# Unrolled steps, routing and the first layer two groups ahead, gates spread by transfers, scans of products

## The edit

All eight steps are written out, with no loop and no register. The gate products of layer 0 from group 2 on, and the low-rank and linear products of the last layer, become split products (`x_hi`, `x_lo`, `x2_hi`, `x2_lo` are new and made by ACT and POOL); those of groups 0 and 1, and the last layer of the last group, stay float32. x1 has three buffers: in step g the scans work on group g+2 and the routing on group g+1. The eight selection products per group go: one product with the identity turns the gates, ACT copies them out, a transfer stores them to device memory, and two transfers read them back to all 128 partitions (`gates_b`, 128 x 8 x 512 float32, two buffers). The logarithm of the forget gate and the exponentials go: one scan of products runs backward over the tokens (`scaling`), another forward (`carry`), and the sum of the scaled inputs stays a third. x1_hi is made by ACT, x1 by DVE from `x_carried`, which POOL makes. `keep_clock(8)` ahead of the last layer goes, `keep_clock(22)` becomes 16, and the eye, block mask and weights of the last layer are loaded later. The diff is cut to its added and unchanged lines; what they replace stands in the listing above.

```diff
...
+        x1 = [sb(f"x1_{p}", [128, N]) for p in range(3)]
+        x1_hi = [sb(f"x1_hi{p}", [128, N], F32R) for p in range(3)]
+        x1_lo = [sb(f"x1_lo{p}", [128, N], F32R) for p in range(3)]
...
+        gates_b = [sb(f"gates_b{p}", [128, E, N]) for p in range(2)]
...
+        GATE_OUT = (bank[0], bank[1], bank[2])
+        PAIRS = ((bank[3], bank[4]), (bank[5], bank[0]), (bank[1], bank[2]), (bank[3], bank[4]))
+        UP = (bank[0], bank[1], bank[2], bank[4], bank[5], bank[0], bank[1], bank[2])
...
+            def spread_gates(a):
+                sp.wait_ge(gate_T_ready, a + 1)
+                sp.dma_start(gate_rows[a].rearrange("(k t) -> k t", t=S), gate_T[:]).then_inc(gate_stored, 16)
+                sp.wait_ge(gate_stored, 16 * (a + 1))
+                if a >= 2:
+                    sp.wait_ge(h_gated_ready, E * (a - 1))
+                for h in range(2):
+                    sp.dma_start(gates_b[a % 2][:, h * E // 2:(h + 1) * E // 2, :].rearrange("p e n -> p (e n)"),
+                                 gate_rows[a, h * E // 2 * N:(h + 1) * E // 2 * N].partition_broadcast(128))\
+                        .then_inc(gates_loaded[h], 16)
...
+            def x1_high(g):
+                act.wait_ge(x1_ready, g + 1)
+                if g >= 3:
+                    act.wait_ge(expert_mm, E * (g - 2))
+                nc.scalar.activation(x1_hi[g % 3][:], x1[g % 3][:], ACT.Copy).then_inc(x1_hi_ready, 1)
...
+            def x2_high(g):
+                act.wait_ge(x2_ready, g + 1)
+                if g >= 1:
+                    act.wait_ge(linear_mm, g)
+                nc.scalar.activation(x2_hi[:], x2[:], ACT.Copy).then_inc(x2_hi_ready, 1)
...
+            def gate_rows_out(a):
+                act.wait_ge(gate_T_mm, a + 1)
+                if a >= 1:
+                    act.wait_ge(gate_stored, 16 * a)
+                nc.scalar.activation(gate_T[:], ROUTE[0:E * GB, S:2 * S], ACT.Copy).then_inc(gate_T_ready, 1)
...
+            def step(g):
+                if g >= 1:
+                    nc.scalar.preload_act_table_set("sigmoid_and_others")
+                    x2_high(g - 1)
+                    if g + 2 < GROUPS:
+                        gates(g + 2)
+                    if g + 1 < GROUPS:
+                        scores(g + 1)
                 nc.scalar.preload_act_table_set("silu_and_others")
...
+                shared(g)
+                if g == 0:
+                    gate_rows_out(0)
+                    x1_high(1)
+                    nc.scalar.preload_act_table_set("sigmoid_and_others")
+                    gates(2)
+                    scores(1)
+                if g + 2 < GROUPS:
+                    nc.scalar.preload_act_table_set("natural_log_exp_and_others")
+                    inverse(g + 2)
+                nc.scalar.preload_act_table_set("gelu_and_others")
                 for e in range(E):
...
+                    expert(g, e)
+                    if e == 1 and g >= 1:
+                        linear(g - 1)
+                    if e == 2 and g + 3 < GROUPS:
+                        x_high(g + 3)
+                    if e == 3 and g + 1 < GROUPS:
+                        gate_rows_out(g + 1)
...
             def retention(g):
...
+                dve.wait_ge(forget_norm_ready, g + 1)
+                if g == 0:
+                    dve.wait_ge(pads_ready, 7)
+                nc.vector.tensor_scalar(seq(ret)[:, :, 1:PAD], seq(forget_norm), EPS, None, ALU.add).then_inc(ret_ready, 1)
+                nc.vector.tensor_copy(seq(pad_cond)[:, :, 0:1], cond[:, g * GB:(g + 1) * GB].unsqueeze(2))\
+                    .then_inc(pad_cond_ready, 1)
+                dve.wait_ge(ret_ready, g + 1)
+                if g >= 1:
+                    dve.wait_ge(scaled_ready, g)
+                nc.vector.tensor_tensor_scan(scaling[:, ::-1], ret[:, ::-1], pad_one[:, ::-1], 1.0, ALU.mult, ALU.add)\
+                    .then_inc(scaling_ready, 1)
...
+            def carry(g):
...
+                dve.wait_ge(pad_cond_ready, g + 1)
+                if g >= 1:
+                    dve.wait_ge(x_carried_ready, g)
+                nc.vector.tensor_tensor_scan(carried[:], ret[:], pad_cond[:], 0.0, ALU.mult, ALU.add)\
+                    .then_inc(carried_ready, 1)
...
             def scaled_sum(g):
...
+                dve.wait_ge(scaled_ready, g + 1)
                 nc.vector.tensor_tensor_scan(scaled_cum[:], scan_mask[:], scaled[:], 0.0, ALU.mult, ALU.add)\
                     .then_inc(scaled_cum_ready, 1)
...
+            def residual1(g):
+                dve.wait_ge(scaled_cum_ready, g + 1)
+                dve.wait_ge(x_carried_ready, g + 1)
+                if g >= 3:
+                    dve.wait_ge(x1_lo_ready, g - 2)
+                tt(seq(x1[g % 3]), seq(x_carried), seq(scaled_cum)[:, :, 1:PAD], ALU.add).then_inc(x1_ready, 1)
...
+            def gates_of_chosen(a):
+                link = gate_link(a, 16)
                 link(nc.vector.tensor_scalar(t1["denom_eps"][:], t1["denom"][:], 1e-9, None, ALU.add), wait=False)
                 link(nc.vector.tensor_scalar(t1["valid"][:], t1["denom"][:], 1e-9, None, ALU.is_gt))
                 link(nc.vector.reciprocal(t1["inv_denom"][:], t1["denom_eps"][:]), wait=False)
...
                 link(nc.vector.tensor_scalar(t1["fallback"][:], t1["valid"][:], -0.5, 0.5, ALU.mult, ALU.add))
                 link(tt(t1["gain_valid"][:], t1["inv_denom"][:], t1["valid"][:], ALU.mult), wait=False)
                 link(tt(t8["even"][:], t8["chosen"][:], wide(t1["fallback"]), ALU.mult))
                 link(tt(t8["gate_a"][:], t8["kept"][:], wide(t1["gain_valid"]), ALU.mult))
...
+                if a == 0:
+                    dve.wait_ge(gate_pad_ready, 1)
+                else:
+                    dve.wait_ge(gate_T_mm, a)
+                tt(gate_pad[:, 0:E * GB].rearrange("p (e j) -> p j e", j=GB), t8["gate_a"][:], t8["even"][:], ALU.add)\
+                    .then_inc(gate_ready, 1)
...
             def expert(g, e):
...
+                dve.wait_ge(gelu_ready, E * g + e + 1)
+                if e % (E // 2) == 0:
+                    dve.wait_ge(gates_loaded[e // (E // 2)], 16 * (g + 1))
+                if e >= 4:
+                    dve.wait_ge(down_mm, E * g + e - 3)
+                tt(h_gated[e % 4][:], gelu[e % 3][:], gates_b[g % 2][:, e, :], ALU.mult).then_inc(h_gated_ready, 1)
...
+            def first_state():
+                dve.wait_ge(inv_sum_ready, 1)
+                tt(input_norm[:], inp[:], inv_sum[:], ALU.mult).then_inc(input_norm_ready, 1)
+                dve.wait_ge(input_norm_ready, 1)
+                dve.wait_ge(cand_ready, 1)
+                tt(new_info[:], input_norm[:], cand[:], ALU.mult).then_inc(new_info_ready, 1)
+                dve.wait_ge(new_info_ready, 1)
+                dve.wait_ge(scaling_ready, 1)
+                tt(seq(scaled)[:, :, 1:PAD], seq(scaling)[:, :, 1:PAD], seq(new_info), ALU.mult).then_inc(scaled_ready, 1)
+                carry(0)
+                dve.wait_ge(carried_ready, 1)
+                tt(seq(x_carried), seq(carried)[:, :, 1:PAD], x_all[:, 0:N].rearrange("p (b s) -> p b s", b=GB), ALU.add)\
+                    .then_inc(x_carried_ready, 1)
+                scaled_sum(0)
+                residual1(0)
+                dve.wait_ge(x1_ready, 1)
+                nc.vector.tensor_copy(x1_hi[0][:], x1[0][:]).then_inc(x1_hi_ready, 1)
                 dve.wait_ge(x1_hi_ready, 1)
...
             def step(g):
...
+                early = g == 0
+                if not early and g + 1 < GROUPS:
+                    route_logits(g + 1)
+                    choose_first(g + 1)
+                shared(g, 0)
+                shared(g, 1)
                 if early:
...
+                    scaled_sum(1)
+                    residual1(1)
+                elif g + 1 < GROUPS:
+                    choose_second(g + 1)
                 shared(g, 2)
                 shared(g, 3)
...
+                if early:
+                    dve.wait_ge(wl_loaded, 16)
+                    nc.vector.tensor_copy(w_hi[:, WL:BLOCKS, :], w_raw[:, WL:BLOCKS, :]).then_inc(wl_hi_split, 1)
+                    dve.wait_ge(v_loaded, 16)
+                    nc.vector.tensor_copy(v_parts[:, :, 0, :], v_all[:]).then_inc(v_hi_split, 1)
+                    route_logits(1)
+                    choose_first(1)
+                    choose_second(1)
+                else:
+                    mask_z1(g - 1)
+                if g + 1 < GROUPS:
+                    chosen_sum(g + 1)
+                if g + 2 < GROUPS:
+                    normalize(g + 2)
+                    retention(g + 2)
+                if g + 1 < GROUPS:
+                    gates_of_chosen(g + 1)
                 for e in range(E):
                     expert(g, e)
...
+                    if e == 0 and g + 2 < GROUPS:
+                        carry(g + 2)
+                    if e == 2 and g + 2 < GROUPS:
+                        scaled_sum(g + 2)
```

(212 more changed lines are left out.)

797 lines of the change are left out of this document (334 added, 463 removed).

## What the kernel has to compute

```python
# layer 0: gated recurrence over the tokens s of a sequence
f, i = sigmoid(x @ W_f.T + b_f), sigmoid(x @ W_i.T + b_i)
forget_norm, input_norm = f / (f + i + EPS), i / (f + i + EPS)
log_cum = cumsum(log(forget_norm + EPS))                   # over s
scaling = exp(log_cum[last] - shifted(log_cum))
x = x + cumsum(scaling * input_norm * (x @ W_h.T + b_h)) + exp(log_cum) * cond
# layer 1: 2 shared experts (256 wide) and the best 2 of 8 routed experts (128 wide), all 8 computed
shared = sum_e((silu(x @ s_w1[e].T) * (x @ s_w3[e].T)) @ s_w2[e].T) / 2
gates  = normalized scores of the top 2, else 0            # one number per token and expert
routed = sum_e(gelu(x @ r_w1[e].T) @ r_w2[e].T * gates[:, e])
x = x + (shared + routed) / 4
# layer 2: a linear layer plus one of rank 16 per sequence, then gelu; layer 3: mask and add
x = x + gelu(x @ W.T + fc_bias + (x @ v / 128) @ u.T / 16 + cond)
x = x + mask * x
```

## The kernel as it stood

| | before |
|---|---|
| median of 3 runs | 280.25 us (280.06 to 280.52) |
| the profiled execution: its time, its span | 279.6 us, 277.8 us |
| PE matmul busy | 262.2 us (94%) |
| DVE busy | 187.9 us (68%) |
| ACT busy | 153.0 us (55%) |
| POOL busy | 86.6 us (31%) |
| chain that ended last | PE 83%, DVE 8%, ACT 5%, issue 2%, POOL 1% |
| DMA | 7.29 MB, mean 26 GB/s |
| mean granted clock of PE | 0.977 of full speed |

### Profiler output for the unedited kernel

How to read it: one execution, slowest core, us unless ns; L and a number is a source line. 1 busy time by engine, 2 the same in 40 slices (tenths; PEclk the granted TensorE clock), 3 DMA queues, 4 the chain that set the end, 5 groups by cost and what they waited for, 6 DMA issues and landing times.

```text
span 277.8 us, 3345 instructions
## 1 busy us (share of the span) xinstructions
PE 262.2 (94%) x918; PEld 159.6 (57%) x918; DVE 187.9 (68%) x439; ACT 153.0 (55%) x236; POOL 86.6 (31%) x66
## 2 busy tenths in 40 slices
PE   8947769999999999999999999999999999999992
PEld 7643546656565665656565655656566656665650
DVE  4789998648783879557974878467964846483422
ACT  2674966437933686447833795357744754444401
POOL 2252707301634124610742144510760106002000
PEclk9986989999999999999999999999999999999998
DMA  6940000000001000010001000000001000100101
GB/s 188 314 157 0 4 0 0 1 0 2 1 0 47 0 2 0 2 47 0 0 0 47 0 0 0 17 31 0 2 0 47 0 0 4 47 0 0 47 2 38
DMA packets 5085, 7.29 MB, mean 26 GB/s; under 512 B 1920, under 2 KB 2816, under 8 KB 4944
## 3 DMA queue, kind: packets, MB, share of 16 engines
q1 hardware_dynamic: 4784, 7.08, 8.1%
q10 hardware_dynamic: 288, 0.05, 0.1%
HBM read 5.03 MB, written 2.10 MB: 26 GB/s over the span
## 4 chain that ended last, share of the span: by engine, by line
PE 83%; DVE 8%; ACT 5%; issue 2%; POOL 1%; ACTq 0%; DVEq 0%; POOLq 0%
PE bank L866 20%; PE bank L756 10%; PE bank L758 10%; PE bank L757 10%; PE bank L862 9%; PE bank L856 6%; PE bank L770 6%; PE bank L836 3%; PE bank L826 3%; PE bank L833 3%; PE bank L907 2%; DVE scaled_cum L485 2%; PE bank L785 1%; PE bank L815 1%; DVE log_cum L476 1%
## 5 line engine op out<-in xcount | busy, mean ns | idle before, releaser
L756 PE MATMUL bank<-x_hi,w_hi 128*128 128x512 f32 x128 | 69.7, 545 | 1.4 <-ACT cand L284 1.2
L866 PE MATMUL bank<-h_gated,down 128*128 128x512 f32 x128 | 63.1, 596 | 0.0
L330 ACT ACTIVATE gelu<-bank 128x512 f32<-128x512 f32 x64 | 36.9, 598 | 47.2 <-PE bank L758 44.1
L601 DVE TENSOR_TENSOR h_gated<-gelu,bank 128x512 f32<-128x512 f32 x64 | 43.5, 681 | 24.9 <-PE bank L856 21.2
L758 PE MATMUL bank<-x_lo,w_hi 128*128 128x512 f32 x128 | 51.0, 399 | 0.0
L757 PE MATMUL bank<-x_hi,w_lo 128*128 128x512 f32 x128 | 50.9, 398 | 0.0
L756 PEld LDWEIGHTS bank<-x_hi,w_hi 128*128 128x128 f32 x128 | 24.4, 191 | 16.4 <-issue 10.6
L862 PE MATMUL bank<-h_shared,down 128*128 128x512 f32 x64 | 31.9, 604 | 1.9 <-DVE h_shared L592 1.9
L757 PEld LDWEIGHTS bank<-x_hi,w_lo 128*128 128x128 f32 x128 | 24.4, 191 | 14.1 <-issue 10.8
L393 POOL TENSOR_TENSOR scaled<-scaling,new_info 128x512 f32<-128x512 f32 x8 | 11.3, 1406 | 65.1 <-ACT scaling L298 65.1
L866 PEld LDWEIGHTS bank<-h_gated,down 128*128 128x128 f32 x128 | 23.7, 189 | 13.3 <-issue 10.0
(11 more groups left out here) (109 smaller groups left out, 381.5 us busy)
## 6 DMA issues: line engine op xcount, KB each, us to landing
out_T<-out_sb SPq DMA_DIRECT2D x8, 256.0 KB, 2.1
x_all<-in_xT SPq DMA_DIRECT2D x1, 1280.0 KB, 10.2
x_all<-in_xT SPq DMA_DIRECT2D x3, 256.0 KB, 5.0
w_raw<-in_r1T SPq DMA_DIRECT2D x1, 512.0 KB, 6.0
down<-in_r2T SPq DMA_DIRECT2D x1, 512.0 KB, 8.2
w_raw<-in_s1T SPq DMA_DIRECT2D x1, 256.0 KB, 5.0
w_raw<-in_s3T SPq DMA_DIRECT2D x1, 256.0 KB, 5.9
down<-in_s2T SPq DMA_DIRECT2D x1, 256.0 KB, 6.4
```

What stands on the lines that cost most here:

```text
L330: nc.scalar.activation(gelu[e % 3][:], bank[e % 3][:], ACT.Gelu).then_inc(gelu_ready, 1)
L601: nc.vector.tensor_tensor(h_gated[e % 4][:], gelu[e % 3][:], GATE[e % 2][:], ALU.mult)\
L756: nc.tensor.matmul(out, w_hi[:, w - W1, :], hi, start=start, stop=False)
L866: nc.tensor.matmul(ACC[:], down[:, SU + e, :], h_gated[e % 4][:], start=False, stop=(e == E - 1))\
```

## Timing with the edit

Change in run time: +7.6%.

The changed kernel takes 301.75 us (median), against 280.24 for the kernel before in the same session: 1.0756 times as long, 95% interval 1.0732 to 1.0781. It is slower, where 259.5 us and faster had been forecast. Of its four runs three lie between 300.89 and 301.75 us; one took 1325.16 us, for a reason that nothing here shows, and is left out of every comparison.

What follows compares the result with a forecast made beforehand. It took PE, busy throughout mid-kernel steps, to bound the kernel: 280.25 - 19 (steps) - 1.8 (clock-holding products) - 4 (first loop) + 4 (DVE stalls) = 259.5 us, 8 in 10 between 249 and 269.

Steps and rivals of the forecast that it cites:

- TensorE's saving: In the seven steps, less PE work: 2.9 us in each of five, 2.4 in the last two, 19 us in all.
- the sum: PE work saved per group: eight selection passes 1.84 us, three gate products 0.51, low-rank product 0.54; 2.9 us in five steps.
- VectorE's price: In the steps, DVE's 20.5 us now lie in about 26 and stall PE 0.6 us a step, 4 in all.
- The start: Before the first step, PE's wait for the first gates and the shorter recurrence chain should about cancel; gates no earlier.
- the loop behind it: In group 0 after the gates, four split and eight down products take about 10 us instead of 14: 4 less.
- The strongest other way: Each group's 2 MB read-back at half rate takes 33 us, longer than a step; kernel near 300 us; slower given 0.07.
- the forecast 1.8: Ahead of the last layer, removing the clock-holding products saves 1.8 us.

## Looking back

### Why the prediction was wrong

**The main cause.** The change moves the spread gates from a PSUM bank to SBUF, so that the gating product on VectorE has both inputs in SBUF, and it gives GpSimd ten operations per group instead of eight. A VectorE operation with two SBUF inputs that begins while a GpSimd operation runs stands still until that one has ended: three such operations ended 0.54 to 0.56 us after it, whenever they had begun. With GpSimd's operations cut to 8 columns and all else kept, the changed kernel took 259.15 us instead of 301.75: 42.6 us, nearly twice the 21.5 by which the change made the kernel slower. With gelu alone read from PSUM, so that the gating product has one SBUF input, it took 280.14 us, and the product 680 ns instead of 944: this one operand is worth 21.6 us, as much as the change lost.

**TensorE's saving was forecast rightly, and low.** The prediction took 2.9 us from each of five steps and 2.4 from the last two. With GpSimd out of the way the step is 26.70 us against 30.57, all of it TensorE: 3.9 less. The 1.0 that the sum lacked lies mostly in small terms: in the traces the linear product takes 0.70 us as a split product against 0.86, the rank-16 product behind it 0.86 against 1.05, the turning of the gates 0.22 against 0.40, and one down product 0.86 against 1.06; one of the selection products had cost 0.43, not 0.23. In the changed kernel itself the last two steps, which prepare no further group, take 24.6 and 23.6 us against 28.0 and 27.1: 3.4 and 3.5 less.

**The step that failed is VectorE's price.** It said that VectorE's work in a step would stay about as it was, 20.5 us (read in a stretch of 29 us; a whole step had 21.9), and would stall TensorE for 0.6 us a step. VectorE's durations were carried over from rows in which the gating product read a PSUM bank, and GpSimd's two further operations were put at nothing. In the steps with a next group to prepare VectorE has 26.2 us of 34.05, and 18.4 of 26.70 when GpSimd is trimmed: 7.8 us of standing still per step, on the path between the inverse of the gate sum and the last gated expert. The step is 34.04 - 26.70 = 7.3 us longer than TensorE's work at full clock, where 0.6 had been forecast. Over the five steps forecast and measurement lie about 28 us apart, and at the start, below, about 18. In the kernel before, operations with two SBUF inputs were also long (forget_norm 829 ns, the scan of the scaled inputs 1850), but VectorE had 30.57 - 21.9 = 8.6 us of a step to spare, and the gating product on the path to the down products, with one input in PSUM, never took more than 0.69 us.

A part of those 7.3 us is the clock. In the step from 142.5 to 176.5 us TensorE stands idle for 5.1 us, of which it waits 3.4 for the fourth gated expert:

```profile
169.42 6.25 PE L884 MATMUL bank<-h_gated,down 128*128 128x512 f32 x10 [3.44 <-DVE h_gated L596]
```

After that wait the granted clock is 0.50 from 170 to 173 us, the lower of its two levels (1.2 and 2.4 GHz), and full again from there. The last five down products take longer at it than in the two last steps, where the clock is full. From the chain of waits of the changed kernel, first in step 5, which shows the same 6.25 us, then in step 6 (start us, length us, what; ten instructions are five products):

```profile
236.45 6.25 PE bank L884 x10
...
263.00 4.29 PE bank L884 x10
```

That is 2.0 us. With gelu read from PSUM or GpSimd trimmed the clock is granted in full through the step, and the same products take 4.56 and 4.29 us.

**The start failed too.** The prediction had the first gated expert about when it came before (45.7 us), the wait for the gates and the shorter recurrence about cancelling, and the loop behind it down from 14 us to 10. It came at 60.5, the loop took 13.1, and step 0 ended at 73.6 instead of 60.0. That the loop gave 1.2 us instead of 4 goes with the clock: TensorE had waited 10.3 us for that first expert, and the granted clock was 0.50 from there to about 66.5 us, where the kernel before has it in full through the loop. The transfers were not what it waited for: with a quarter of the bytes it came at 61.0. VectorE now does the routing of group 1 and part of the state of group 2 before the first gated expert, and waits 8.7 us for TensorE's routing product of that group, which stands behind seven others. Put ahead of them, it made the kernel 3.7 us faster (298.01). With GpSimd trimmed step 0 ended 8.0 us sooner, at 65.6. These two were not run together, so how they add is open. In the changed kernel 10.3 us of VectorE's work on groups 1 and 2 lie between that routing product and the first gated expert (50.2 to 60.5 us); how much of it an order of its own would save, no run shows.

**The strongest other way had the right time for the wrong reason.** It priced transfers that come too late at about 300 us. They land in 6.0 us (1024 KB each), and with a quarter of the bytes the kernel took 301.1 us, the same within the noise.

At the end, ahead of the last layer, the products that were put there to hold the clock are gone. That gave 0.9 us, not the forecast 1.8, since in the kernel before the last x2 (267.84 to 268.53 us), for which the last layer waits, ran beside them. And that 259.15 lies so near the 259.5 of the forecast is partly chance: that run leaves results of GpSimd out, its start is worse than forecast (step 0 ends at 65.6 us, not 56), and its steps are better.

### What to carry to other kernels

Before an operand of VectorE moves from PSUM to SBUF, look at what GpSimd does at that time: the same product of 128 x 512 cost 0.68 us with one input in PSUM and up to 1.75 with two in SBUF, and its mean in the trace of before (681 ns) did not foretell that of the new form (944). Work given to GpSimd to relieve VectorE can cost VectorE most of its length: beside a GpSimd operation of 1.29 us an operation of 0.69 us took 1.81. Here letting ScalarE write its result back into the PSUM bank was enough to win 21.6 us. And when TensorE's part of a step is cut, the new step has to be estimated from the new length of the chain on the next engine, not from that engine's old busy share.

### What the runs showed that was not expected

The standing still does not look like a sharing: VectorE ended 0.54 to 0.56 us after GpSimd in three cases, about as if its operation had begun only then. It strikes a single-input tensor_scalar as well: one of 4 elements per partition took 1.03 us beside GpSimd's scaled, and 0.14 with GpSimd trimmed; one of 512 (ret) has a mean of 1.14 against 0.43. It works the other way too, as one step with gelu read from PSUM shows, VectorE first:

```profile
154.83 1.26 DVE L503 TENSOR_TENSOR_SCAN scaled_cum<-scan_mask,scaled 128x516 f32<-128x516 f32 x1
```

```profile
154.96 2.19 POOL L427 TENSOR_TENSOR x<-x,act 128x512 f32<-128x512 f32 x1
```

Here the scan begins first and is not held up; GpSimd's x3 begins 0.13 us behind it, takes 2.19 us and ends 1.06 us after the scan. In the kernel before it had a mean of 1.285. In the changed kernel, where the order is the other way round, it is the scan that takes 2.30.

ScalarE's gelu written back into its own PSUM bank takes 579 ns against 595 into SBUF, so the way round the collision cost ScalarE no busy time.
